# A wait ahead of attention's last products with Z, and the last task's output in four banks

### Which function is being tuned?

```python
x = L0_attn_a_x                                   # [2, 2048, 256] float32
x = x + _L0_attn_a_ref(_layernorm(x), gamma, w_qkva)     # gated scan
x = x + _L0_ffn_ref(_layernorm(x), W1, b1, W2, b2)
x = x + _L0_attn_b_ref(_layernorm(x), W_q, W_k, W_v, W_o)
x = x + _L0_ffn_ref(_layernorm(x), W1, b1, W2, b2)

# _L0_attn_b_ref, 16 heads of 64:
def step(carry, qkv):
    S_K, C_QV, G = carry
    q_t, k_t, v_t = qkv
    k_C = einsum('bhk,bhkv->bhv', k_t, C_QV)
    G = G + k_t[..., :, None] * k_C[..., None, :]
    S_K = S_K + k_t[..., :, None] * k_t[..., None, :]
    C_QV = C_QV + q_t[..., :, None] * v_t[..., None, :]
    S_C = einsum('bhkj,bhjv->bhkv', S_K, C_QV)
    return (S_K, C_QV, G), einsum('bhk,bhkv->bhv', q_t, S_C - G)
# out = outs @ W_o

# _L0_ffn_ref:
h = einsum('bsd,fd->bsf', x, ternary(W1)) + b1
h = gelu(h)                                       # 1024 wide
out = einsum('bsf,df->bsd', h, ternary(W2)) + b2
```

### Which lines change?

The wait for `add_out` in `bs_banks_free` is left out for the products behind the last chunk (j = 32). For the last task, each chunk of 128 tokens gets a bank of its own (banks 6, 7, 0, 1, the first 256 columns of each), its own count of `down_ready`, an addition of 128x256 in place of half of one of 128x512, and a store of its own of 128 KB in place of half of one of 256 KB. Banks 0 and 1 belong to the task before, so part 4 of the last task waits until that task's two additions are done.

```diff
--- before.py
+++ after.py
@@ -1047,6 +1047,7 @@
             LAG = 2
             TASKS = 2 * NBLK
             DO = (UB[0], OB)
+            LAST_OUT = (*OB, *UB[0])
             EARLY, EARLY_PARTS = FC + 3, 2
             HB = (WB[1], WB[0], UB[1][1], UB[1][0])
 
@@ -1182,14 +1183,16 @@
                     if i + 1 < NBLK:
                         ln.sp_move(sp, b, k32, moves(b, i + 1))
                     i, b = (t - 1) // 2, (t - 1) % 2
-                    for j in range(2):
+                    parts = CH if t == TASKS else 2
+                    for j in range(parts):
+                        n = CH // parts
                         sp.wait_ge(d_xadd[b], 2 * i + j + 1)
-                        sp.dma_start(out_view[b, :, i * CH + 2 * j:i * CH + 2 * j + 2, :],
-                                     rows(b, i, 2 * j, 2).rearrange("p (n d) -> p n d", d=D)).then_inc(stored, 16)
+                        sp.dma_start(out_view[b, :, i * CH + n * j:i * CH + n * j + n, :],
+                                     rows(b, i, n * j, n).rearrange("p (n d) -> p n d", d=D)).then_inc(stored, 16)
                 sp.wait_ge(w1_loaded, 16)
                 sp.wait_ge(w2_loaded, 16)
                 sp.wait_ge(wq_loaded, 32)
-                sp.wait_ge(stored, 16 * 2 * B * NBLK)
+                sp.wait_ge(stored, 16 * (2 * B * NBLK + 2))
                 sp.wait_ge(k_landed, 64 * CHUNKS)
                 sp.wait_ge(u_landed, 64 * LAST_STATE)
                 sp.wait_ge(ln.rows_landed, 64 * (moves(1, NBLK - 1) + 1))
@@ -1366,11 +1369,15 @@
                             pe.wait_ge(o_low, 2 * CHUNKS)
                     c = part // 2
                     dst = bank[DO[b][c // 2]][:, (c % 2) * D:(c % 2 + 1) * D]
+                    if t == TASKS - 1:
+                        dst = bank[LAST_OUT[c]][:, 0:D]
+                        if part == 4:
+                            pe.wait_ge(d_xadd[0], 2 * NBLK)
                     for f in range(part % 2 * (FC // 2), (part % 2 + 1) * (FC // 2)):
                         nc.tensor.matmul(dst, hid_hi(b, f)[:, c * P:(c + 1) * P], w2t_again[:, f, :], start=(f == 0), stop=False)
                         last = nc.tensor.matmul(dst, hid_lo(b, f)[:, c * P:(c + 1) * P], w2t_again[:, f, :],
                                                 start=False, stop=(f == FC - 1))
-                    if part % 4 == 3:
+                    if part % (2 if t == TASKS - 1 else 4) == (1 if t == TASKS - 1 else 3):
                         last.then_inc(down_ready[b], 1)
 
                 def bs_banks_free(j, b):
@@ -1384,7 +1391,7 @@
                     else:
                         if j:
                             pe.wait_ge(v_done, 2 * j)
-                        if j > 1:
+                        if 1 < j < CHUNKS:
                             pe.wait_ge(x_added, j - 1)
 
                 def key_scores(j):
@@ -1691,6 +1698,13 @@
                     dve.wait_ge(down_ready[b], 2 * i + j + 1)
                     nc.vector.tensor_tensor(rows(b, i, 2 * j, 2), bank[DO[b][j]][:, :], rows(b, i, 2 * j, 2),
                                             ALU.add).then_inc(d_xadd[b], 1)
+
+                def add_last(c):
+                    i, b = NBLK - 1, 1
+                    if c == 0:
+                        dve.wait_ge(b2_added[b], NBLK)
+                    dve.wait_ge(down_ready[b], 2 * i + c + 1)
+                    nc.vector.tensor_tensor(rows(b, i, c), bank[LAST_OUT[c]][:, 0:D], rows(b, i, c), ALU.add).then_inc(d_xadd[b], 1)
 
                 def normalise_for(b, i):
                     dve.wait_ge(ln.rstd_done[b], START + nd + i + 1)
@@ -1812,8 +1826,8 @@
                         if f == 5:
                             add_down(t - 1, 0)
                     add_down(t - 1, 1)
-                for j in range(2):
-                    add_down(TASKS - 1, j)
+                for c in range(CH):
+                    add_last(c)
 
             return Stage(sync, gpsimd, tensor, scalar, vector)
 
```

### What does the profiler show before the change?

The page is one execution under the profiler, slowest core; times in us unless marked ns, Lnnn a source line. Parts: engine busy times, 40 slices in busy tenths (PEclk is TensorE's granted clock), DMA queues, the critical chain, the costliest instruction groups (busy, mean ns, idle before and its releaser), DMA issues.

```text
span 1003.8 us, 41890 instructions
## 1 busy us (share of the span) xinstructions
PE 978.2 (97%) x18990; PEld 892.3 (89%) x18990; DVE 615.0 (61%) x1312; ACT 488.2 (49%) x941; POOL 112.9 (11%) x178
## 2 busy tenths in 40 slices
PE   8999899999999999999999999999999998999998
PEld 7888799999899999999999999899989997789997
DVE  7888877863446545556465456554645666657763
ACT  5676776644344434443443354334433445547663
POOL 2461322320000000000000000000000000112240
PEclk9999999999999999999999999999999999999999
DMA  9422212233424433442443432442344255312321
GB/s 322 146 73 84 71 56 85 75 136 108 129 66 138 141 108 108 135 138 94 130 128 109 149 108 91 146 148 68 129 134 124 97 181 150 129 54 74 127 82 46
DMA packets 76578, 115.84 MB, mean 115 GB/s; under 512 B 8816, under 2 KB 63472, under 8 KB 75376
## 3 DMA queue, kind: packets, MB, share of 16 engines
q1 hardware_dynamic: 76128, 113.15, 34.7%
q10 hardware_dynamic: 272, 0.00, 0.0%
HBM read 60.17 MB, written 52.95 MB: 113 GB/s over the span
## 4 chain that ended last, share of the span: by engine, by line
PE 93%; DVE 3%; issue 1%; ACT 1%; DMA 1%; POOL 0%; SPq 0%; POOLq 0%; DVEq 0%; ACTq 0%
PE bank L262 7%; PE bank L1266 6%; PE bank L263 6%; PE bank L264 6%; PE bank L1292 5%; PE bank L1277 4%; PE bank L1256 4%; PE bank L1326 3%; PE bank L1303 3%; PE bank L860 3%; PE bank L862 3%; PE bank L1370 3%; PE bank L1352 3%; PE bank L1371 3%; PE bank L1314 3%; PE bank L1353 3%
## 5 line engine op out<-in xcount | busy, mean ns | idle before, releaser
L1641 DVE STREAM_TRANSPOSE k<-kt 128x512 f32<-128x512 f32 x64 | 43.2, 694 | 100.3 <-ACT kt L1506 100.3
L1506 ACT COPY kt<-bank 128x512 f32<-128x512 f32 x64 | 37.6, 587 | 131.3 <-PE bank L264 131.3
L1669 DVE TENSOR_TENSOR ot_lo<-bank,ot_hi 128x512 fp32r<-128x512 f32 x64 | 41.2, 686 | 95.1 <-ACT ot_hi L1529 95.1
L1511 ACT COPY qt<-bank 128x512 f32<-128x512 f32 x64 | 37.6, 587 | 102.4 <-PE bank L264 102.4
L1516 ACT COPY v_all<-bank 128x512 f32<-128x512 f32 x64 | 37.6, 587 | 91.7 <-PE bank L1258 91.7
L1281 PE MATMUL bank<-qt,state_z 64*64 64x64 f32 x2048 | 73.2, 221 | 3.2 <-DVE xres L1677 2.3
L1277 PE MATMUL bank<-qt,state_s 64*64 64x64 f32 x2048 | 72.9, 221 | 3.2 <-issue 2.8
L1326 PE MATMUL bank<-wo_hi,ot_hi 128*128 128x256 f32 x256 | 74.7, 292 | 0.4 <-issue 0.4
L1277 PEld LDWEIGHTS bank<-qt,state_s 64*64 64x64 f32 x2048 | 66.1, 134 | 9.8 <-issue 4.0
L262 PE MATMUL bank<-ln_xhi,wq_hi 128*128 128x256 f32 x256 | 73.8, 288 | 1.0 <-issue 1.0
L262 PE MATMUL bank<-ln_xhi,wk_hi 128*128 128x256 f32 x256 | 73.5, 287 | 0.0
(11 more groups left out here) (170 smaller groups left out, 2870.4 us busy)
## 6 DMA issues: line engine op xcount, KB each, us to landing
k_rows_scratch<-k SPq DMA_DIRECT2D x32, 512.0 KB, 3.4
k<-k_rows_scratch SPq DMA_DIRECT2D x128, 128.0 KB, 2.9
landed<-u_rows_scratch SPq DMA_DIRECT2D x124, 128.0 KB, 3.0
u_rows_scratch<-C_turned_u SPq DMA_DIRECT2D x30, 512.0 KB, 3.4
ln_xn<-x_rows_scratch SPq DMA_DIRECT2D x88, 128.0 KB, 3.1
x_rows_scratch<-B_turned SPq DMA_DIRECT2D x8, 512.0 KB, 2.6
x_rows_scratch<-C_turned SPq DMA_DIRECT2D x8, 512.0 KB, 3.6
out_dram<-xres SPq DMA_DIRECT2D x16, 256.0 KB, 3.0
```

### What were the times without the change?

| | |
|---|---|
| time, three executions | 1005.39, 1005.6 and 3298.64 us; median 1005.6 |
| the profiled execution | 1005.52 us, span 1003.8 us |
| busy share | PE 97%, PEld 89%, DVE 61%, ACT 49%, POOL 11% |
| chain that ended last | PE 93%, DVE 3%, issue 1%, ACT 1%, DMA 1% |
| store of the output (L1187) | 16 of 256 KB, 3.0 us from issue to landing |
| other transfers, issue to landing | 512 KB (k_rows_scratch) 3.4 us; 128 KB (k) 2.9 us |

### Faster or slower?

About level: a run takes 0.38% less time than it did.

The changed kernel takes 1001.42 us (median of 15 executions, 998.66 to 1003.92) against 1005.6 us of the kernel before (15 executions beside it). The ratio is 0.9962, with a 95% interval of 0.9951 to 0.9973: 3.8 us less, between 2.7 and 4.9; the medians alone are 4.2 us apart. One of the 15 executions before took 3298.64 us, and the ratio leaves it out. The gain is clear of the noise and far inside 2%.

The account below looks back on a forecast made before the run. TensorE, busy 97% of the span and carrying 93% of the chain, was taken as the bound. Stop 2.3, low clock 1.7 and tail 0.4 sum to 4.4 us: 1005.6 to about 1001.3 us, range 1000.2 to 1003.4.

Parts of the forecast that it names:

- the stop: Attention's end, amid the last products with Z: TensorE's wait for the residual addition goes, 2.27 us, all on the chain.
- the low clock: Eight matmuls of up(8) and up(9) behind the stop: no fall to 0.50, 1.86 us for 3.57, 1.7 us less.
- the tail: Behind TensorE's last product: smaller last addition and last store, 0.4 us less together.
- The addition: Last addition, in the tail: 256 columns take 0.42 us in place of 0.69 for 512, 0.3 us less.
- the last store: End of the tail: 128 KB in place of 256 KB, 0.1 to 0.2 us less.
- no new wait: Behind the removed stop: inputs ready in time, ot_lo with under 1 us to spare; if ot_lo becomes the wait, 1003 us.

Follow-up runs that it names:

- The tail alone: Kernel before with the wait kept and only the last task's four banks, four additions of 256 columns and four stores of 128 KB: 1002.82 us, ratio 0.9989.

### Why was the prediction right, with two sizes off?

The main cause of the gain is the stop. Ahead of the second half of the last products with Z, TensorE stood for 2.27 us until a residual addition on the vector engine was through, which reads a bank that these products do not touch. With the wait alone taken out, the kernel took 1001.17 us, 3.6 us less than before (ratio 0.9964, 0.9950 to 0.9977), of 3.8 us for the whole change (ratio 0.9962). Those 3.6 us hold the stop, its restart and, in part of the executions, a stretch at half clock behind it.

- The prediction took the stop for 2.27 us, all on the chain of work that ends last: right. Without the wait the 64 products run in one group, and 4.02 us are gone from the stretch between attention's out product ahead of them and the end of the span (2.27 the stop, 0.23 the restart, 1.52 the slow clock that the profile before has). The term lacked the restart: the 64 products take 2.08 us unbroken and 2.31 in two halves, 0.23 us more gain.
- The prediction had the stop bring the low clock, and expected none without it: the mechanism is right. With the wait kept and the stop filled by 18 matmuls nobody needs, the clock stayed at 1.00, the same stretch was 1.50 us shorter than in the profile before, and none of 11 executions had a mean clock of 0.998 or less (a fall of the kind in the profile lowers the mean by 0.0017). The term was mis-sized twice. The eight matmuls of 512 columns behind the stop take 2.05 us at full clock, not 1.86, as the first takes 0.43, so a fall costs 1.5 us and not 1.7. And the prediction booked that as part of every execution, from one profile. The tail alone, with the same stop of 2.27 us, was profiled at a clock of 1.00, and the mean clock is 0.998 or less in 27 of 47 executions with the stop and in 2 of 46 without. What the change gives back on average is thus 0.53 x 1.5 = 0.8 us, not 1.7 (0.53 is 27 of 47 less 2 of 46). This is the step that failed. The Trainium skill, "TensorE: Matmul & The Clock Gate", section "What's actually happening", has the two levels, 1.2 and 2.4 GHz, and says that the chip's watch over the engine runs freely and does not start anew with the kernel, so that the point of a change differs from run to run; that the fall comes in some executions of one kernel and not in others fits this, though no run here shows the watch itself.
- The prediction gave the tail 0.4 us: too little. It gave 0.72 (4.92 to 4.20 us from the last addition's start to the end of the span; 4.17 with the tail alone). The addition went from 0.69 to 0.42 us, as forecast; the last store gave 0.45 and not 0.1 to 0.2, as SyncE's wait for it fell from 1.8 to 1.4 us, and the four last stores landed 2.1 us after their issue with 256 KB and 1.7 with 128. The rows taken for that estimate, 512 against 128 KB with 0.5 us between them, were of transfers in the busy middle of the kernel and in opposite directions. The Trainium skill, "DMA: Bandwidth & Descriptors", section "Anatomy of one DMA — SWDGE (gpsimd) path", models a transfer issued by GpSimd as about 2.0 us plus bytes over 436 GB/s; by it 128 KB less would be an estimated 0.3 us. The traces show a little more, 0.4 to 0.45 us, for stores issued by SyncE.
- The prediction expected no new wait: right. The nearest, for `ot_lo` (the low part of attention's output, which the last out product reads), has 0.9 us to spare: it is written at 883.98 us and the out product starts at 884.89. No wait of TensorE is left from 872 us on, so the two extra stores and the wait for the other task's banks hold up nothing that the trace shows.

Summed with the measured sizes: 2.27 + 0.23 + 0.8 + 0.72 = 4.0 us, beside 4.2 between the medians and 3.8 (2.7 to 4.9) by the ratio. That the forecast of 4.4 came this close is in part luck: the overstated clock term (0.9 too much) and the understated tail and restart (0.55 too little) partly cancelled. The forecast was compared with a median of 1005.6; another 31 executions of the same kernel had 1004.18.

Two alternatives are worth knowing. Keeping the wait and putting the residual addition ahead of the statistics on the vector engine leaves a stop of 0.56 us and took 1001.63 us, 2.4 us less than before (0.9976, 0.9964 to 0.9987). The tail alone took 1002.82 us, a ratio of 0.9989 whose interval (0.9975 to 1.0002) includes no change; that it helps is shown by the 0.7 us in the traces (0.72 in the changed kernel, 0.75 with the tail alone) rather than by the times.

### What carries over to other kernels?

Look at every wait of a saturated engine and ask whether what comes behind it really uses what the wait protects; a helper written for the loop's body often waits too much behind the last pass. Price a stop of a few microseconds as its length plus the chance of a slow stretch behind it, and take that chance from the mean clocks of many executions, not from the one profile. Where a part of a change is worth less than the spread of the times (here 0.7 us in a spread of 5), compare traces from a common event instead of whole spans.

### What was not expected of the hardware?

- The clock's fall behind a stop is a matter of chance at these lengths: with the stop of 2.27 us 27 of 47 executions have the mean clock of a fall, and with seven stops put into one execution it came behind those of 2.51, 2.53, 2.55 and 3.76 us, but not behind those of 2.54, 2.12 and 1.98. Two profiles have it behind a stop of 1.74 us. Behind a stop of 0.56 us it did not come; the only low mean clock of those 12 executions belongs to a fall elsewhere.
- The slow stretch is alike wherever a profile has it, some 3.4 us at a granted clock of 0.50. Behind the stop of 2.27 us the eight matmuls of 512 columns take 3.57 us in it in place of 2.05, which is 1.5 us; what it costs elsewhere was not measured by itself.
- A stop also costs a restart: 0.23 us for two groups of 32 products of 64x64 against one group of 64.
